# A graph attention layer on eight cores: score weights ahead of the bias row, masks ahead of the finish in units 0 and 1, output statistics of half 0 on ScalarE, the last store in two parts

## The chip, the cores and the metric

The kernel runs on the 8 cores of one Trainium2 chip, one batch element on each. A core has TensorE (PE, matrix products into PSUM), VectorE (DVE), ScalarE (ACT), GpSimd (POOL) and the queue engine SyncE (SP), which run by themselves and wait for each other through semaphores. The metric is the device time in microseconds of the slowest core of a run, as the median of several runs.

## The reference

For each batch element there are N = 2048 nodes with D = 256 features x and a 0/1 matrix of edges. The layer has four heads of width 64:

```python
h = einsum('nd,hde->hne', x, W)
weight[h,i,j] = leaky_relu(e_src[h,i] + e_dst[h,j], 0.01)    # e_src = h . a_src[0], e_dst = h . a_dst[0]
attention = softmax(where(adj == 0, -1e9, weight), axis=-1)
dst = attention @ h + bias
out = relu(dst) + h                                          # per head
out = (out - mean) / sqrt(var + 1e-6) * gamma + beta         # over the 64 columns of a head
y = layernorm(x + concat_heads(out), eps=1e-5)               # over all 256 columns
```

## The kernel before

**The method.** The exponential of a sum is a product, and leaky_relu has two slopes, so every weight is one of two products of a row factor and a column factor: the upper one where the sum is positive, the lower one where it is not. The kernel never builds the weights. It builds for each head two byte masks of the edges, "upper" and "lower", and multiplies them with the node features, which have been scaled by the column factor before (tiles Xh: high and low f16 parts of each of the two scaled copies). The two results are joined with the row factor afterwards.

**Units.** The work is cut into 8 units: 2 halves of 1024 rows times 4 heads, n = 4 * half + head. Each unit has 4 quarters q of its source nodes; this text calls two quarters a pair, so unit n has the pairs 2n and 2n + 1. Each pair passes through three stages:

- ScalarE compares (`compare_pair`, lines 385 to 404; for unit 0 `compare`, lines 370 to 383) and writes bytes into Us. Us holds two pairs: pair k may be compared when VectorE has made the masks of pair k - 2.
- VectorE makes the masks from Us and the edges Mt (`masks`, lines 621 to 636, instructions of lines 633 and 636) into one of three slots of GL. It waits for the compares of the pair, and for TensorE to be done with the pair three before.
- TensorE multiplies (`products`, lines 524 to 539): 256 matmuls for a pair, into one of two sets of accumulators.

When all of a unit's products are there, VectorE runs `unit(n)` (lines 662 to 676): the finish (lines 655 to 660) joins the parts, divides and adds h; then come the statistics of the head's layernorm (lines 668 to 676). ScalarE takes the square root (`unit_deviation`, line 409), VectorE inverts it (`unit_factors`, line 681), and GpSimd (`apply`, lines 320 to 332) normalises and adds the result into xr, which holds x and becomes y. Every engine works down its own list; nothing reorders it. On ScalarE the root of unit n - 2 stands between the two pairs of unit n (lines 439 to 443), so the second pair of unit n isn't compared before unit n - 2 has its statistics.

**Before the units.** ScalarE's queue loads the bias row and wc, the weights from which TensorE makes the score weights (line 475). VectorE copies those into We, TensorE makes the spread scores (line 484) and then the features of 16 tiles (line 492). The bias row is multiplied out to all partitions (line 469). The edges come as eight loads of 512 KB from GpSimd's queue; the scores of units 2 to 7 and x for the residual come on SyncE's. GpSimd makes most of the operands Xh (`operands`, lines 303 to 311), those of heads 1 to 3 while TensorE is at units 0 and 1. `mean_parts` (lines 704 to 714) makes a correction that only the last quarter of unit 0 needs.

**The tail.** The last unit's last pair is made in two groups of four row tiles (line 571), so that its finish can begin with the first (lines 832 to 857). The finished rows are stored in three parts (lines 288 to 290): half 0, and each group of half 1.

## Time and profile before

| | |
|---|---|
| median of 3 runs | 244.94 us (244.62 to 247.22) |
| the profiled execution | 243.76 us |
| its span, first to last instruction, slowest core (core 5) | 241.9 us |
| spans of the other cores | 237.6 to 241.3 us |
| busy: VectorE, TensorE, ScalarE, GpSimd | 198.9 (82%), 181.0 (75%), 175.9 (73%), 129.8 us (54%) |
| the chain that ended last | VectorE 54%, TensorE 34%, no cause shown 7%, DMA 3% |

No engine is busy throughout. The page's line of the chain follows the last instruction back, at each step to what released it. That VectorE has the largest share both of busy time and of the chain says where to look first, but what a moved instruction is worth is read from the stage in which it stands. All times of the trace here are of core 5 and are microseconds from the start of its span; the profiled execution took 1.9 us more than that span.

### The profile page before, as it was taken

The numbers are of one execution on the slowest core, as the hardware profiler recorded it, in microseconds if no ns is written. First come the engines' busy times: TensorE is split into PE (matmuls) and PEld (weight loads), VectorE is DVE, ScalarE is ACT, GpSimd is POOL, SyncE is SP. The second block draws the span as 40 slices with busy tenths as digits, with TensorE's granted clock in tenths as the row PEclk, the third lists the DMA queues.
The fourth block names the chain that finished last, engine by engine and source line by source line (L and its number), as shares of the span: only waits on it lengthen the run. The fifth ranks groups of instructions, "written<-read, shape, count | busy, mean of one in ns | idle before, by whom it ended". The sixth has DMA issues, their size and how long they took to land.

```text
span 241.9 us, 9420 instructions; the slowest of 8 cores (237.6 to 241.9 us)
## 1 busy us (share of the span) xinstructions
PE 181.0 (75%) x4300; PEld 170.7 (71%) x4300; DVE 198.9 (82%) x401; ACT 175.9 (73%) x166; POOL 129.8 (54%) x104
## 2 busy tenths in 40 slices
PE   6599929955857589939886988899599797995000
PEld 5458718954857489939886988899599796994000
DVE  2049988999219995999599999999996999999881
ACT  2419985886998089969992999999999996006320
POOL 1060007989999999910495960896492095452000
PEclk9689985799799979976979999999679999999655
DMA  5959999999992000003950020000000000000522
GB/s 91 311 68 76 77 88 86 89 93 123 111 129 77 3 3 3 5 1 74 269 186 3 5 77 16 3 5 3 3 3 3 3 7 3 3 5 0 173 93 93
DMA packets 7524, 14.89 MB, mean 62 GB/s; under 512 B 563, under 2 KB 5046, under 8 KB 7478
## 3 DMA queue, kind: packets, MB, share of 16 engines
q0 software_dynamic: 1152, 4.19, 20.8%
q1 hardware_dynamic: 6176, 9.77, 14.5%
q8 instruction: 35, 0.57, 1.0%
q10 hardware_dynamic: 150, 0.27, 0.6%
q14 instruction: 11, 0.09, 0.1%
HBM read 24.65 MB, written 2.16 MB: 111 GB/s over the span
## 4 chain that ended last, share of the span: by engine, by line
DVE 54%; PE 34%; issue 7%; DMA 3%; ACT 0%; ACTq 0%; DVEq 0%
DVE GL L636 10%; DVE GL L633 9%; PE acc L535 6%; PE acc L531 6%; PE acc L532 6%; PE acc L533 6%; DVE st L668 3%; DMA wc<-w_cols 3%; DVE acc L656 2%; DVE acc L658 2%; DVE st L686 2%; DVE hx L660 2%; DVE low L655 2%; PE acc L484 2%; PE acc L492 2%
## 5 line engine op out<-in xcount | busy, mean ns | idle before, releaser
L531 PE MATMUL acc<-Xh,GL 128*128 128x65 f16 x1024 | 145.0, 198 | 17.8 <-DVE GL L636 17.8
L535 PE MATMUL acc<-Xh,GL 128*128 128x65 f16 x1024 | 144.7, 199 | 8.6 <-issue 8.6
L533 PE MATMUL acc<-Xh,GL 128*128 128x65 f16 x1024 | 144.7, 199 | 2.5 <-issue 2.5
L532 PE MATMUL acc<-Xh,GL 128*128 128x65 f16 x1024 | 144.9, 200 | 1.5 <-issue 1.5
L531 PEld LDWEIGHTS acc<-Xh,GL 128*128 128x128 fp8e4 x1024 | 104.3, 102 | 21.6 <-DVE GL L636 16.9
L401 ACT ACTIVATE Us<-sB,sd 128x1024 fp8e4<-128x1024 f32 x84 | 112.0, 1449 | 0.0
L535 PEld LDWEIGHTS acc<-Xh,GL 128*128 128x128 fp8e4 x1024 | 104.0, 102 | 6.5 <-issue 6.5
L533 PEld LDWEIGHTS acc<-Xh,GL 128*128 128x128 fp8e4 x1024 | 104.4, 102 | 2.6 <-issue 2.6
L532 PEld LDWEIGHTS acc<-Xh,GL 128*128 128x128 fp8e4 x1024 | 103.5, 101 | 1.9 <-issue 1.9
L636 DVE SCALAR_TENSOR_TENSOR GL<-Us,Mt 128x2048 uint32<-128x2048 uint32 (+1 forms) x19 | 46.2, 2430 | 0.0
L396 ACT ACTIVATE Us<-sB,sd 128x1024 int32<-128x1024 f32 x28 | 30.6, 1140 | 19.0 <-DVE GL L636 15.3
L633 DVE TENSOR_TENSOR GL<-Us,Mt 128x2048 uint32<-128x2048 uint32 (+1 forms) x19 | 43.9, 2312 | 0.2
L309 POOL TENSOR_TENSOR Tt<-hb,Bx 128x520 f32<-128x520 f32 (+1 forms) x18 | 21.6, 1202 | 21.7 <-DVE Bx L787 20.5
L328 POOL TENSOR_TENSOR hx<-hx,lnM 128x512 f32<-128x512 f32 x7 | 9.7, 1389 | 35.1 <-DVE rs L681 35.1
L382 ACT ACTIVATE Us<-sB,sd 128x1024 fp8e4<-128x1024 f32 x16 | 20.9, 1417 | 6.1 <-DVE sd L605 6.1
L311 POOL TENSOR_TENSOR Xh<-Tt,Xh 128x520 f16<-128x520 f32 (+1 forms) x18 | 22.5, 1250 | 1.5
L655 DVE TENSOR_TENSOR low<-acc,rowf 128x520 f32<-128x520 f32 (+1 forms) x9 | 5.7, 630 | 17.0 <-PE acc L538 16.9
L331 POOL TENSOR_TENSOR hb<-hb,hx 128x512 f32<-128x512 f32 x7 | 18.7, 2676 | 0.5
L318 POOL TENSOR_TENSOR hb<-hb,betaB 128x512 f32<-128x512 f32 x8 | 10.3, 1288 | 14.9 <-DMA hb<-x 14.4
L310 POOL TENSOR_SCALAR Xh<-Tt 128x520 f16<-128x520 f32 (+1 forms) x18 | 16.6, 924 | 1.6
L330 POOL TENSOR_TENSOR hx<-hx,gammaB 128x512 f32<-128x512 f32 x7 | 14.8, 2116 | 0.5
L492 PE MATMUL acc<-We,GL 128*128 128x264 f32 x64 | 14.6, 388 | 0.0
(131 smaller groups left out, 211.9 us busy)
## 6 DMA issues: line engine op xcount, KB each, us to landing
Mt<-adj_cols POOLq DMA_DIRECT2D x8, 512.0 KB, 25.2
sB<-score_rows SPq DMA_DIRECT2D x6, 512.0 KB, 10.4
GL<-x_cols SPq DMA_DIRECT2D x4, 512.0 KB, 8.7
hb<-x SPq DMA_DIRECT2D x2, 1024.0 KB, 10.5
out<-hb SPq DMA_DIRECT2D x1, 1024.0 KB, 4.5
out<-hb SPq DMA_DIRECT2D x2, 512.0 KB, 3.3
wc<-w_cols ACTq DMA_DIRECT2D x1, 256.0 KB, 7.1
We<-w_rows SPq DMA_DIRECT2D x1, 256.0 KB, 8.3
```

What stands on the lines that cost most here:

```text
L309: chain(G.tensor_tensor(t, hb[:, ts, h, :], factors, ALU.mult))
L311: return G.tensor_tensor(lo, t, hi, ALU.subtract)
L382: return nc.scalar.activation(Us[:, q, :, c], sB[:, n % SCORE_SLOTS, :], ACT.Relu, bias=sd[:, h, 1, 4 * q + c:4 * q + c + 1], scale=1.0, s ...
L396: nc.scalar.activation(words, sB[:, n % SCORE_SLOTS, :], ACT.Relu, bias=sd[:, h, 1, 4 * (q + m):4 * (q + m) + 1], scale=1.0, saturate=True ...
L401: last = nc.scalar.activation(Us[:, q + m, :, c], sB[:, n % SCORE_SLOTS, :], ACT.Relu, bias=sd[:, h, 1, 4 * (q + m) + c:4 * (q + m) + c + ...
L492: last = nc.tensor.matmul(acc[:, t % 4, 0:WE], xT[:, t // 4, kb, t % 4 * P:(t % 4 + 1) * P], We[:, kb, 0:WE], start=(kb == 0), stop=(kb == ...
L531: nc.tensor.matmul(to[:, 0:E1], upper[:, :, c], v[:, 0:E1], start=first, stop=False, skip_group_check=True)
L532: nc.tensor.matmul(to[:, 0:E1], upper[:, :, c], v[:, E1:2 * E1], start=False, stop=False, skip_group_check=True)
L533: nc.tensor.matmul(to[:, E1:2 * E1], lower[:, :, c], v[:, 2 * E1:3 * E1], start=False, stop=False, skip_group_check=True)
L535: last = nc.tensor.matmul(to[:, E1:2 * E1], lower[:, :, c], v[:, 3 * E1:4 * E1], start=False, stop=(q == Q - 1 and c == 3), skip_group_che ...
L633: last = V.tensor_tensor(g, u, m, ALU.bitwise_and)
L636: V.scalar_tensor_tensor(l, u, 0xFFFFFFFF, m, ALU.bitwise_xor, ALU.bitwise_and).then_inc(gl_done, 1)
```

## The change

It has six parts. (1) ScalarE's queue issues the load of wc ahead of the bias row, and the matmul of the bias row moves on TensorE from ahead of the score weights to behind the spread scores; its copy on VectorE moves behind the spread scores too. (2) On ScalarE the three exponentials of `factors` stand behind compare (3, 2) of unit 0 instead of (3, 1). (3) On VectorE the copies of gamma and beta stand ahead of the masks of unit 0's quarter 2, and the masks of its quarter 3 ahead of `mean_parts`. (4) In units 0 and 1 the second masks of the next unit stand ahead of `unit(n)`. (5) The mean and variance of half 0's rows are made by ScalarE, with sums that it accumulates beside a copy and a square, instead of by VectorE; `unit_factors` of unit 6 stands between the last two masks, and the statistics of half 1's first three heads stand inside the first group of the last finish. (6) The last store goes out in two of two row tiles each.

```diff
@@ scalar
-            act.dma_start(const_rows[:, 0], bias.rearrange("(o h) e -> o (h e)", o=1)).then_inc(bias_in, 16)
             act.dma_start(wc[:], w_cols).then_inc(w_in, 16)
+            act.dma_start(const_rows[:, 0], bias.rearrange("(o h) e -> o (h e)", o=1)).then_inc(bias_in, 16)
...
-                    if (q, c) == (3, 1):
+                    if (q, c) == (3, 2):
                         factors()
...
                 compare_pair(n, 2)
+            junk = Xh[0][:].rearrange("p t e -> p (t e)").bitcast(F32)[:, 0:HT * D].rearrange("p (t d) -> p t d", d=D)
+            act.wait_ge(res, H)
+            for t in range(HT):
+                last = nc.scalar.activation(junk[:, t], xr[:, t, :], ACT.Copy, accum_out=nsum[:, t:t + 1])
+            last.then_inc(sum2, 1)
+            act.wait_ge(sum2, 1)
+            nc.scalar.activation(nmean[:], nsum[:], ACT.Copy, scale=-1.0 / D).then_inc(sum2, 1)
             unit_deviation(LAST - 1)
-            deviation(mv[:, :, 1], rs2[:], var2, std2, 1, epsO)
+            act.wait_ge(sum2, 2)
+            for t in range(HT):
+                last = nc.scalar.activation(junk[:, t], xr[:, t, :], ACT.Square, bias=nmean[:, t:t + 1], scale=1.0,
+                                            accum_out=ssum[:, t:t + 1])
+            last.then_inc(var2, 1)
+            act.wait_ge(var2, 1)
+            nc.scalar.activation(rs2[:], ssum[:], ACT.Sqrt, bias=epsO[:, 0:1], scale=1.0 / D).then_inc(std2, 1)
@@ tensor
-            pe.wait_ge(bias_in, 16)
-            pe.wait_ge(row_set, 1)
-            nc.tensor.matmul(acc[:, MISC, 0:D], one_row[:], const_rows[:, 0], start=True, stop=True).then_inc(bias_full, 1)
             pe.wait_ge(w_in, 16)
...
                 last.then_inc(sB_full, 1)
 
+            pe.wait_ge(bias_in, 16)
+            pe.wait_ge(row_set, 1)
+            nc.tensor.matmul(acc[:, MISC, 0:D], one_row[:], const_rows[:, 0], start=True, stop=True).then_inc(bias_full, 1)
             pe.wait_ge(we_in, 16)
@@ vector
+
+            take_spread(0)
             dve.wait_ge(bias_full, 1)
             V.tensor_copy(biasB[:], acc[:, MISC, 0:D]).then_inc(bias_set, 1)
-
-            take_spread(0)
...
             lower_operands(1)
-            masks(0, 2, 1)
             dve.wait_ge(consts_full, 1)
             V.tensor_copy(gammaB[:], acc[:, MISC, 0:D])
             V.tensor_copy(betaB[:], acc[:, MISC, D:2 * D]).then_inc(consts_set, 1)
+            masks(0, 2, 1)
+            masks(0, 3, 1)
             mean_parts()
-            masks(0, 3, 1)
...
             for n in range(LAST - 1):
-                unit(n)
-                masks(n + 1, 2, 2)
+                if n < 2:
+                    masks(n + 1, 2, 2)
+                    unit(n)
+                else:
+                    unit(n)
+                    masks(n + 1, 2, 2)
...
             masks(LAST, 2, 1)
+            unit_factors(LAST - 1)
             masks(LAST, 3, 1)
-            unit_factors(LAST - 1)
-            dve.wait_ge(res, H)
-            out_stats(0, 0, HT, 0, slice(0, D))
-            out_variance(0, HT, 1, mv, var2, 1)
-            out_factors(0, 0, HT, mv, rs2, std2, 1)
+            dve.wait_ge(std2, 1)
+            chain(V.reciprocal(rs2[:], rs2[:]))
+            V.tensor_tensor(nmr[:, 0], nmean[:], rs2[:], ALU.mult).then_inc(nm_done, 1)
 
             n, h = LAST, H - 1
-            dve.wait_ge(res, LAST)
-            out_stats(1, 0, HT, 0, slice(0, h * HO))
...
                 chain(last)
+                if g == 0:
+                    dve.wait_ge(res, LAST)
+                    out_stats(1, 0, HT, 0, slice(0, h * HO))
...
-            last.then_inc(y_last, 1)
+                if t % 2 == 1:
+                    last.then_inc(y_last, 1)
@@ sync
-            store(y_last, 1, HT + 4, 4)
+            store(y_last, 1, HT + 4, 2)
+            store(y_last, 2, HT + 6, 2)
```

On VectorE, from the first masks of unit 1 (into slot GL2) to the first masks of unit 2 (GL1), the list of before reads as follows. The rows with low, acc, rd and hx are the finish of unit 0, those with st and lnT its statistics.

```order
L633 TENSOR_TENSOR GL2<-Us,Mt 128x2048
L636 SCALAR_TENSOR_TENSOR GL2<-Us,Mt 128x2048
L655 TENSOR_TENSOR low<-acc,rowf 128x520
...
L676 TENSOR_SCALAR lnV<-lnT 128x8
L633 TENSOR_TENSOR GL0<-Us,Mt 128x2048
L636 SCALAR_TENSOR_TENSOR GL0<-Us,Mt 128x2048
L640 TENSOR_REDUCE guard<-hb 128x1 x2
L633 TENSOR_TENSOR GL1<-Us,Mt 128x2048
```

The second masks of unit 1 (GL0) now stand ahead of unit 0's finish, and those of unit 2 (GL2) ahead of unit 1's.

```order
L650 TENSOR_TENSOR GL2<-Us,Mt 128x2048
L653 SCALAR_TENSOR_TENSOR GL2<-Us,Mt 128x2048
L650 TENSOR_TENSOR GL0<-Us,Mt 128x2048
L653 SCALAR_TENSOR_TENSOR GL0<-Us,Mt 128x2048
L672 TENSOR_TENSOR low<-acc,rowf 128x520
...
L693 TENSOR_SCALAR lnV<-lnT 128x8
L657 TENSOR_REDUCE guard<-hb 128x1 x2
L650 TENSOR_TENSOR GL1<-Us,Mt 128x2048
L653 SCALAR_TENSOR_TENSOR GL1<-Us,Mt 128x2048
L650 TENSOR_TENSOR GL2<-Us,Mt 128x2048
```

On ScalarE the list of before ends, behind the last compares (Us), with the root of unit 6 (rs1), the root for half 0's rows (rs2) and their rescaling (hb).

```order
L401 ACTIVATE Us<-sB,sd 128x1024 x6
L409 ACTIVATE rs1<-lnV,epsH 128x8
L409 ACTIVATE rs2<-mv,epsO 128x8
L449 ACTIVATE hb<-hb,nmr,rs2 128x256 x8
L409 ACTIVATE rsh<-mvh,epsH 128x4
```

Eight copies with a sum and the mean now stand ahead of unit 6's root, and eight squares with a sum behind it.

```order
L405 ACTIVATE Us<-sB,sd 128x1024 x6
L451 ACTIVATE Xh0,nsum<-hb 128x256 x8
L454 ACTIVATE nmean<-nsum 128x8
L413 ACTIVATE rs1<-lnV,epsH 128x8
L458 ACTIVATE Xh0,ssum<-hb,nmean 128x256 x8
L462 ACTIVATE rs2<-ssum,epsO 128x8
L466 ACTIVATE hb<-hb,nmr,rs2 128x256 x8
```

## Rows read from the trace of the kernel before

**Rows 1.** The page, part 2: granted TensorE clock in tenths, 40 slices of 6.05 us.
```profile
PEclk9689985799799979976979999999679999999655
```

**Rows 2.** Waits: engine, line, what it waited for, us in total, times, longest.
```profile
DVE low L655 <- PE acc L538: 16.9, 4, 9.7
...
PE acc L535 <- issue: 8.6, 4, 3.8
```

**Rows 3.** Windows, unit 3: length, busy us and instructions by engine, granted clock, DMA share, GB/s.
```profile
141.94:160.61 18.67, 17.23 (x521) 16.99 (x522) 18.16 (x36) 18.67 (x17) 9.57 (x5) 1.00 0.09 32
```

**Rows 4.** Timeline (start, us, engine, line, names, shapes, idle before), ScalarE queue, start.
```profile
1.26 0.36 ACTq L366 DMA_DIRECT2D wc<-w_cols  x1
```

**Rows 5.** Timeline, TensorE, start of the program and before unit 0.
```profile
8.44 1.87 PE L475 MATMUL acc<-ac,wc 128*128 128x4 f32 x8 [3.68 <-DMA wc<-w_cols]
...
39.76 2.07 PE L515 MATMUL acc<-const_rows,one_row 1*128 1x256 f32 x4
```

**Rows 6.** Timeline, VectorE, units 0 to 3.
```profile
49.10 0.41 DVE L707 TENSOR_SCALAR hf<-acc 128x256 f32<-128x256 f32 x1
...
53.17 1.21 DVE L633 TENSOR_TENSOR GL<-Us,Mt 128x1024 uint32<-128x1024 uint32 x1
...
71.89 0.70 DVE L655 TENSOR_TENSOR low<-acc,rowf 128x520 f32<-128x520 f32 x1 [9.73 <-PE acc L538]
...
79.38 3.26 DVE L633 TENSOR_TENSOR GL<-Us,Mt 128x2048 uint32<-128x2048 uint32 x1
...
90.65 2.71 DVE L636 SCALAR_TENSOR_TENSOR GL<-Us,Mt 128x2048 uint32<-128x2048 uint32 x1
95.95 0.70 DVE L655 TENSOR_TENSOR low<-acc,rowf 128x520 f32<-128x520 f32 x1 [2.60 <-PE acc L538]
...
102.57 3.25 DVE L633 TENSOR_TENSOR GL<-Us,Mt 128x2048 uint32<-128x2048 uint32 x1
...
107.95 0.19 DVE L681 RECIPROCAL rs<-rs 128x8 f32<-128x8 f32 x1
...
118.90 0.70 DVE L655 TENSOR_TENSOR low<-acc,rowf 128x520 f32<-128x520 f32 x1 [2.89 <-PE acc L538]
...
132.41 0.19 DVE L681 RECIPROCAL rs<-rs 128x8 f32<-128x8 f32 x1
```

**Rows 7.** Timeline, ScalarE, mask compares of units 1, 2, 4 and 7.
```profile
56.41 2.19 ACT L396 ACTIVATE Us<-sB,sd 128x1024 int32<-128x1024 f32 x2 [2.80 <-DVE GL L636]
...
85.74 2.20 ACT L396 ACTIVATE Us<-sB,sd 128x1024 int32<-128x1024 f32 x2 [5.93 <-DVE GL L636]
...
132.52 2.20 ACT L396 ACTIVATE Us<-sB,sd 128x1024 int32<-128x1024 f32 x2 [4.31 <-DVE GL L636]
...
193.07 2.20 ACT L396 ACTIVATE Us<-sB,sd 128x1024 int32<-128x1024 f32 x2 [0.19 <-DVE GL L636]
...
209.54 0.30 ACT L409 ACTIVATE rs<-lnV,epsH 128x8 f32<-128x8 f32 x1 [6.33 <-DVE lnV L676]
```

**Rows 8.** Timeline, ScalarE, accumulator read of a sum, and the rescaling of half 0.
```profile
10.29 0.19 ACT L426 ACTIVATION_READ_ACCUMULATOR GL<-GL 128x1 f32 x1
...
219.24 4.06 ACT L449 ACTIVATE hb<-hb,nmr,rs 128x256 f32<-128x256 f32 x8 [1.50 <-DVE nmr L701]
```

**Rows 9.** Timeline, GpSimd, last addition of unit 6.
```profile
217.91 1.28 POOL L331 TENSOR_TENSOR hb<-hb,hx 128x512 f32<-128x512 f32 x1
```

**Rows 10.** Timeline, VectorE, tail.
```profile
219.22 2.18 DVE L686 BATCH_NORM_STATS2 st<-hb 128x6 f32<-128x192 f32 x8
221.43 0.43 DVE L655 TENSOR_TENSOR low<-acc,rowf 128x260 f32<-128x260 f32 x1
```

**Rows 11.** Line 531: durations in ns (min/median/max), first and last start.
```profile
L531 PE MATMUL acc<-Xh,GL x1024: 190/193/262, 43.6 to 220.4; 128*128 128x65 f16 x171
```

**Rows 12.** DMA issues: out and in, queue, count, KB each, median us to landing.
```profile
out<-hb SPq DMA_DIRECT2D x1, 1024.0 KB, 4.5
out<-hb SPq DMA_DIRECT2D x2, 512.0 KB, 3.3
```

More of the change, by code:

```diff
@@ L43 @@
 OUT_STEPS = 4
-FIRST_STORES = 16 * 3
+FIRST_STORES = 16 * 4
 class Steps:
@@ L143, in fast_pass @@
         st2 = sb("st2", [P, HT, 12])
-        mv = sb("mv", [P, HT, 2])
+        nsum = sb("nsum", [P, HT])
+        nmean = sb("nmean", [P, HT])
+        ssum = sb("ssum", [P, HT])
         mvt = sb("mvt", [P, HT, 2])
@@ L219, in fast_pass @@
         res = sem("res")
+        sum2 = sem("sum2")
         var2 = sem("var2")
@@ L364, in _ @@
         def _(act):
+            act.dma_start(wc[:], w_cols).then_inc(w_in, 16)
             act.dma_start(const_rows[:, 0], bias.rearrange("(o h) e -> o (h e)", o=1)).then_inc(bias_in, 16)
-            act.dma_start(wc[:], w_cols).then_inc(w_in, 16)
             for i, src in ((1, gamma), (2, beta)):
```

## The prediction

> **What bounds the kernel now.** I read the views in this order. The page's shares and its chain say that VectorE is busy for 82% of the span and is the largest part of the chain, with TensorE next; so the question is how the two hand work to each other. The waits [rows 2] show that VectorE itself sits idle for 16.9 us in four waits for the last product of a unit, 9.7 of them in one. Then I went to the timelines. On VectorE [rows 6] the reader sees the 9.73 us of idle time before the finish of unit 0 at 71.89, and that the masks into which TensorE and ScalarE run next (79.38) stand behind that finish. On ScalarE [rows 7] the compares wait 2.80, 5.93 and 4.31 us for masks up to 132.52; from there they run back to back, six pairs in 193.07 - 132.52 = 60.55 us, 10.1 us each with the roots, and the wait ahead of the last pair is 0.19. So up to unit 3 the three engines wait in turn for each other, and from 132.52 ScalarE is the bound with VectorE just keeping up. Behind 203.2 (209.54 - 6.33) ScalarE is nearly idle, and the tail is VectorE alone.
>
> Below, Ak is the compare of pair k, Mk its masks, Pk its products, Un the finish and statistics of unit n.
>
> **Start (part 1).** The load of wc goes out one issue earlier, 0.36 us [rows 4], and TensorE waited for it until 8.44 [rows 5]: a gain of 0.4, perhaps 0.6. Against it the bias row's matmul, which lay in that wait, now lies between the spread scores and the features. It is half of the L515 row, 2.07 / 2 = 1.0 us [rows 5]; that row ran mostly at the half clock of 1.2 GHz (slices of 8 and 5 tenths around it), while the place it moves to has 8 and 9 tenths [rows 1], so 0.5 us is nearer. Bounds: gain 0.6, loss 0.7. I take 0. The later copy on VectorE waits with the features anyway.
>
> **Unit 0 (parts 2 and 3).** The exponentials move behind one more compare, which falls into ScalarE's wait for the sums that they read; nothing is lost, and the last compare of unit 0 isn't on the path. `mean_parts` took 53.17 - 49.10 = 4.1 us [rows 6]. Without it in front, the masks of quarter 3 end at 56.4 - 4.1 = 52.3, and A3, which waited for them until 56.41, starts when A2 ends, at 56.41 - 2.80 = 53.6 [rows 7]. The correction of `mean_parts` comes 3 us later, at 56.4, while unit 0's last quarter is multiplied in the last part of the stretch up to 71.89: hidden. If ever TensorE is there by 56, up to 3 us would show.
>
> **Units 0 and 1 (part 4).** With 10.1 us a pair A3 ends at 63.7 and A4 at 73.8. M3 needs A3 and P0, and took from 79.38 to the start of A5 at 85.74, 6.3 us with GpSimd working beside it; it now runs from 63.7 to 70.0, inside the 9.73 us of idle time. U0 starts at 71.9 as before and ends at 79.4. A5 stands behind the root of unit 0, so it starts at 79.8 and not at 85.74. VectorE's next work, the guard and M4, took from 85.7 to 90.65 + 2.71 = 93.4, so ends at 79.4 + 7.7 = 87.1 now. M5 waits for A5 until 79.8 + 10.1 = 89.9: an added wait of 2.8 us, and U1 is queued behind it, though its products can be there at 71.9 + 2 x 8.6 = 89.1 (a unit of 521 matmuls is 17.23 us at full clock [rows 3]). M5 took 107.95 - 102.57 = 5.4, so U1 starts at 95.3; it started at 95.95. The gain comes behind it: from U1's start to the end of M7 it was 132.41 - 95.95 = 36.5 us, of which 5.4 was M5 and 2.89 a wait for TensorE [rows 6]. Both go: 36.5 - 5.4 - 2.9 = 28.2, and M7 ends at 123.5 instead of 132.4. **Gain 8.9 us.** The others must keep up. TensorE: P2 to P5 end at 71.9 + 4 x 8.6 = 106.3, and U2 begins at 95.3 + 6.6 + 8.1 = 110.0, 3.7 later; P6 ends by 118.6, 4.9 before P7 can start. ScalarE: A6 to 100.0, the root of unit 1 at 101.9 to 102.2, A7 to 112.3, A8 to 122.4, 1.1 before A9. So A9 starts at 123.5, where it started at 132.52, and the stretch up to 203.2 is carried over as it is, since ScalarE's 10.1 us a pair set it. Bounds of this part: 10.5, if VectorE's masks meet GpSimd less; 5, with the stalls of the first rival.
>
> **Tail (part 5), at the times of before.** The eight copies with a sum cost between 8 x 0.51 (L449: 4.06 us for eight) and 8 x (0.51 + 0.19) with the accumulator read [rows 8], 4.1 to 5.6 us, and fit from 203.2 to unit 6's root at 209.54. The squares follow from 209.8 to between 213.9 and 215.4; the root, and the 1.5 us that VectorE took from root to nmr [rows 8], give 215.8 to 217.3. The finish of group 0 also needs its products. The last matmul begins at 220.4 [rows 11]; group 1 has 132 of them at 33 ns [rows 3], 4.4 us, so group 0 is done at 216.4. It can start at 216.6 (middle of the ScalarE bounds, just behind TensorE) instead of 221.43 [rows 10]: 4.8 us. The statistics of half 1's three heads, 2.18 us [rows 10], come back inside group 0, where ScalarE's root hides at most a little of them. They need GpSimd's unit 6, which ended at 219.2 [rows 9] and gets its factors earlier now; they stand some 4 us behind 216.6, so it isn't late. **Gain 2.6 us**, bounds 1.9 and 2.8. The rescaling of half 0 (4.06 us) then lies at about 217 to 221 on ScalarE, ahead of the root of group 0, which is needed behind the moved statistics: hidden. If they were not moved there, it would cost 1 to 2 us.
>
> On these 16 small instructions the Trainium skill speaks against the change: "VectorE: DVE Perf Modes", The TRN2 errata, says that an instruction of ScalarE pays a fixed extra latency however small it is, and gives 224 cycles plus one per element, 0.40 us for 256 as an estimate from that page. The trace's L449 is dearer, 0.51 us each; by the page's figure the squares would end at 213.0 and TensorE would set the start, by the trace's upper bound ScalarE does, for 0.8 us of difference.
>
> **Store (part 6).** A store of 1 MB took 4.5 us and one of 512 KB 3.3 [rows 12], 0.6 us for each 256 KB. The last store is half as large, so it lands up to 0.6 us earlier; if the first half is still in its way, nothing. I take 0.5.
>
> **Sum.** 0 + 8.9 + 2.6 + 0.5 = 12.0 us. The profiled execution took 243.76, so 231.8; the median is 1.2 us above that execution, so **232.9 us**.
>
> **Rivals.**
> 1. The middle gives part back. TensorE stood still for 8.6 us in four pauses of up to 3.8 us that no wait explains [rows 2], while transfers were running. P6 starts 9 us earlier, among the loads of x for the residual, and has 4.9 us to spare; two pauses of 3.8 would push P7 by 2.7. And VectorE follows ScalarE so closely (0.19 us ahead of the last pair) that masks which meet GpSimd more often slow the later units by about 1 us in two of them. Together 4 to 5 us: 237.
> 2. The tail gains little: the accumulated sums cost more than 0.7 us each, say 1.0, so that the squares end at 217.8 and the finish starts at 219.7. Gain 1.7 - 2.2 = -0.5, and the store's half gains nothing: 244.94 - 8.9 + 0.5 = 236.5.
> 3. The swap doesn't do what it says: M3 isn't ready before unit 0's products are, because A3 is held up. Then U0 waits for M3. With A3 where it was (66.3) M3 ends at 72.6, 0.7 us late, and everything behind follows by 0.7; for the gain to fall to half, A3 would have to end 4 us later still. That time is 237 too. Against it: A3's only wait was for the masks that now come earlier.
> 4. Slower. The bias row's matmul lay between TensorE's first matmuls and wc; without it TensorE is idle from about 4.1 until wc is there. The clock was granted at 6 tenths in the second slice and 8 in the third [rows 1], so it rose during the spread scores. If after the longer pause it stays at 1.2 GHz through the features, their 64 matmuls take 1.8 us a tile in place of the 0.8 to 0.9 at which VectorE takes them, 16 tiles, about 15 us. It decides from the point where the half clock lasts beyond 13 of the 16 tiles: 244.94 - 12.0 + 15 = 248. Against it: the run of matmuls during which the clock rose is unbroken in the new order as well.
>
> Beside rival 4, the Trainium skill, "TensorE: Matmul & The Clock Gate", The HAM clock gate, says that the clock is at half by default and after idleness and returns with sustained work. By that rule the same work brings the clock back at the same point, which agrees with the rise in the third slice and is why rival 4 has little weight.
>
> **Chances.** The forecast, 230 to 235: 0.66. Rival 1: 0.17. Rival 2: 0.09. Rival 3: 0.03. Rival 4: 0.03. No measurable change, by causes that I don't see: 0.02. The predicted time is the forecast's, 232.9. With every part at its better bound the gain is 0.6 + 10.5 + 2.8 + 0.6 = 14.5, so 230.4; single executions differ by about 1 us, so the range begins at 229.5. It reaches up to 238.0, which takes in most of rivals 1 and 2. A change of under 1% (2.4 us) can't be told from none here. Faster by more: 0.94; within: 0.03; slower: 0.03.
>
> **What would show it.** In the profile of the changed kernel: no idle time of 9 us before the first L672, and M3 (L650, L653) inside it; A5 near 80 and A9 near 123.5; an idle of 2 to 3 us on VectorE ahead of M5; U1 close to its old time; ScalarE back to back from A9; the squares at about 0.5 to 0.7 us each; the finish of the last group 0 about 4.8 us closer to the end of the compares. Wrong would be: the start of the features moved by more than 1 us, new pauses of TensorE in unit 3 so that U3 waits for it, or a wait of VectorE for rs2.

## The result, and the profile after

The changed kernel takes **236.76 us** (median of 4 runs, 236.12 to 237.19) against 245.09 us (4 runs, 244.62 to 247.22) of the kernel before beside it: a ratio of 0.964, interval 0.958 to 0.970. The profiled execution took 236.12 us, its slowest core, now core 3, a span of 234.3. Of the 12.0 us forecast 8.3 came by the medians and 7.6 by the profiled executions. The time lies inside the range, but outside the forecast's own 230 to 235: it is there because the range was made to take in rival 1, at whose 237 it stands.

The page of the changed kernel, busy time by engine and the granted clock; the clock of before is in [rows 1]:

```profile
PE 180.6 (77%) x4300; PEld 169.9 (72%) x4300; DVE 196.7 (84%) x385; ACT 182.8 (78%) x199; POOL 141.9 (61%) x104
...
PEclk9679995699589999999599998599889999799755
```

VectorE's and TensorE's work is what it was, within 2.2 us; the time came out of waiting. GpSimd has the same instructions and is busy for 12.1 us more (129.8 before). It has nothing new to do; its instructions stand in VectorE's way longer, and VectorE's in its. That is the line to remember from here on.

VectorE of the changed kernel, units 0 to 4, to be laid beside [rows 6]. L650 and L653 are the masks, the first L672 of each unit its finish, L662 a look at the edges; in brackets the idle time before:

```profile
63.73 2.60 DVE L650 TENSOR_TENSOR GL<-Us,Mt 128x2048 uint32<-128x2048 uint32 x1 [1.69 <-ACT Us L405]
...
72.81 0.70 DVE L672 TENSOR_TENSOR low<-acc,rowf 128x520 f32<-128x520 f32 x1 [3.85 <-PE acc L555]
...
106.64 3.04 DVE L650 TENSOR_TENSOR GL<-Us,Mt 128x2048 uint32<-128x2048 uint32 x1
109.60 2.71 DVE L653 SCALAR_TENSOR_TENSOR GL<-Us,Mt 128x2048 uint32<-128x2048 uint32 x1
112.23 0.69 DVE L672 TENSOR_TENSOR low<-acc,rowf 128x520 f32<-128x520 f32 x1
...
117.47 2.29 DVE L650 TENSOR_TENSOR GL<-Us,Mt 128x2048 uint32<-128x2048 uint32 x1
119.68 2.28 DVE L653 SCALAR_TENSOR_TENSOR GL<-Us,Mt 128x2048 uint32<-128x2048 uint32 x1
...
132.93 0.69 DVE L672 TENSOR_TENSOR low<-acc,rowf 128x520 f32<-128x520 f32 x1
...
140.24 3.29 DVE L650 TENSOR_TENSOR GL<-Us,Mt 128x2048 uint32<-128x2048 uint32 x1
143.46 3.34 DVE L653 SCALAR_TENSOR_TENSOR GL<-Us,Mt 128x2048 uint32<-128x2048 uint32 x1
147.58 1.61 DVE L662 TENSOR_TENSOR seen<-seen,Mt 128x1024 uint32<-128x1024 uint32 x1
...
157.43 0.70 DVE L672 TENSOR_TENSOR low<-acc,rowf 128x520 f32<-128x520 f32 x1 [1.90 <-PE acc L555]
```

M3 stands in the idle time ahead of unit 0's finish, which shrank from 9.73 to 1.69 + 3.85. The finish of unit 1 (95.1) and that of unit 3 (132.9) stand where they were forecast (95.3 and 133.0), but that of unit 2 does not: it was forecast at 110.0 and comes at 112.23. The finish of unit 4, forecast at 160.6 - 8.9 = 151.7, comes at 157.43. In the windows from the start of U3 to the end of M9 one sees why. Changed kernel, core 3, then the kernel before, core 5 (length, then busy us and instructions of PE, PEld, DVE, ACT, POOL, granted clock, DMA share, GB/s):

```profile
132.93:146.84 13.91, 8.63 (x256) 8.38 (x256) 13.59 (x25) 10.23 (x10) 11.18 (x8) 0.91 0.10 40
```

```profile
141.94:151.80 9.86, 8.46 (x256) 8.33 (x256) 9.54 (x24) 9.86 (x9) 1.23 (x1) 1.00 0.16 57
```

The same block of VectorE's list takes 13.9 us in place of 9.9, and GpSimd is busy beside it for 11.2 us in place of 1.2. GpSimd comes late, as its timeline in the changed kernel shows:

```profile
110.26 3.05 POOL L315 TENSOR_TENSOR Xh<-Tt,Xh 128x520 f16<-128x520 f32 x1
120.81 10.04 POOL L322 TENSOR_TENSOR hb<-hb,betaB 128x512 f32<-128x512 f32 x4 [7.50 <-DMA hb<-x]
130.93 2.97 POOL L332 TENSOR_TENSOR hx<-hx,lnM 128x512 f32<-128x512 f32 x1
...
137.84 1.04 POOL L332 TENSOR_TENSOR hx<-hx,lnM 128x512 f32<-128x512 f32 x1
```

In the kernel before:

```profile
102.53 1.15 POOL L311 TENSOR_TENSOR Xh<-Tt,Xh 128x520 f16<-128x520 f32 x1
118.06 5.36 POOL L318 TENSOR_TENSOR hb<-hb,betaB 128x512 f32<-128x512 f32 x4 [14.39 <-DMA hb<-x]
```

Its last operands are ready at 113.3 and no longer at 103.7. In the idle time before, GpSimd had VectorE out of its way; now the masks run beside it. The x for the residual may only be loaded behind these operands and behind the four maxima of VectorE (the guard rows). In the kernel before, the maxima came last: on core 5 they ended at 110.35 and x was issued at 110.38. In the changed kernel, on core 3, they end at 104.96 and it is the operands that come last: x is issued at 113.40. The order is the same on all eight cores of each. So x comes 3 us later while VectorE's units 2 and 3 stand 7 to 9 us earlier, and the additions, which ran beside the finish of unit 2, meet looks and masks: they take 10.04 us and not 5.36. Behind them the end of unit 0's application and all of unit 1's, which had ended 1.2 us into U3, fall into U3 and M9.

The Trainium skill, "SBUF — State Buffer", Who interferes with whom, says that a VectorE instruction with two inputs in SBUF contends with a GpSimd instruction that reads SBUF, and that the one which issues second stands still until the other is done. The trace agrees in direction: an instruction of the masks takes 2.28 us alone (at 119.68, while GpSimd waits for x) and 3.29 to 3.38 us beside GpSimd; GpSimd's last instruction of an operand (L315) takes 1.15 us alone and 3.05 beside VectorE.

**By stages.** The cores of the changed kernel differ by 6.2 us in span, so I compare means over the eight cores, taken from each core's timeline at the reciprocal in the finish (L674), as distances between units. Where a run's stages are given below, they are of its one profiled execution.

| us, mean of 8 cores | U0 at | U0-U1 | U1-U2 | U2-U3 | U3-U4 | U4-U6 | U6-group 0 | group 0-1 | group 1-end | span |
|---|---|---|---|---|---|---|---|---|---|---|
| before | 72.7 | 23.4 | 23.0 | 23.5 | 18.7 | 41.5 | 17.4 | 7.0 | 12.6 | 239.9 |
| changed | 71.7 | 23.1 | 16.8 | 23.5 | 21.5 | 40.9 | 13.6 | 9.2 | 12.1 | 232.3 |

So the middle (U0 to U6) gave 130.2 - 125.7 = 4.5 us where 8.9 were forecast; U6 to the end, from 37.1 to 34.9, gave 2.1 of 3.1; the start 0.9, where 0 was forecast. Most of what the middle is short of lies in two places: U1 to U2, forecast at 110.0 - 95.3 = 14.7 us and 16.1 to 17.1 on each of the eight cores, and U3 to U4, 2.8 us longer than before.

The tail of the changed kernel on ScalarE, sum, square and root of half 0 (a row each of eight), and on VectorE the first finish of the last unit, to be read with [rows 8, 10]:

```profile
197.50 0.39 ACT L451 ACTIVATE Xh<-hb 128x256 f32<-128x256 f32 x1
197.80 0.18 ACT L451 ACTIVATION_READ_ACCUMULATOR Xh<-hb 128x1 f32 x1
197.89 0.40 ACT L451 ACTIVATE Xh<-hb 128x256 f32<-128x256 f32 x1
...
204.14 0.49 ACT L458 ACTIVATE Xh<-hb,nmean 128x256 f32<-128x256 f32 x1
...
208.21 0.30 ACT L462 ACTIVATE rs<-ssum,epsO 128x8 f32<-128x8 f32 x1
```

```profile
207.28 2.07 DVE L653 SCALAR_TENSOR_TENSOR GL<-Us,Mt 128x1024 uint32<-128x1024 uint32 x1
209.28 0.19 DVE L845 RECIPROCAL rs<-rs 128x8 f32<-128x8 f32 x1
209.50 0.78 DVE L846 TENSOR_TENSOR nmr<-nmean,rs 128x8 f32<-128x8 f32 x1
212.20 0.43 DVE L672 TENSOR_TENSOR low<-acc,rowf 128x260 f32<-128x260 f32 x1 [1.93 <-PE acc L555]
216.25 2.18 DVE L703 BATCH_NORM_STATS2 st<-hb 128x6 f32<-128x192 f32 x8
```

The sums follow each other every 0.40 us and the squares every 0.49, read included. nmr is there at 210.3, and the finish waits for TensorE alone.

### The profile page after: what moved, and what is told of

Read it like the earlier page. It is cut to its first block, busy times and chain, and to the rows that moved or that the text cites. A ratio compares the mean times of both kernels' runs of the same rounds, so it can differ in the third digit from the quotient of the medians.

```text
span 234.3 us, 9437 instructions; the slowest of 8 cores (228.1 to 234.3 us)
## 1 busy us (share of the span) xinstructions
PE 180.6 (77%) x4300; PEld 169.9 (72%) x4300; DVE 196.7 (84%) x385; ACT 182.8 (78%) x199; POOL 141.9 (61%) x104
## 3 DMA queue, kind: packets, MB, share of 16 engines
q0 software_dynamic: 1152, 4.19, 21.7%
## 4 chain that ended last, share of the span: by engine, by line
DVE 52%; PE 32%; issue 6%; ACT 4%; DMA 3%; SPq 0%; DVEq 0%
DVE GL L653 10%; DVE GL L650 10%; PE acc L552 6%; PE acc L548 6%; PE acc L549 6%; PE acc L550 6%; DMA GL<-x_cols 3%; ACT Us L405 3%; DVE seen L662 3%; DVE st L685 3%; PE acc L498 3%; PE acc L509 2%; DVE acc L673 2%; DVE acc L675 2%; DVE hx L677 2%
## 5 line engine op out<-in xcount | busy, mean ns | idle before, releaser
L548 PE MATMUL acc<-Xh,GL 128*128 128x65 f16 x1024 | 144.4, 198 | 14.7 <-DVE GL L653 14.7
L548 PEld LDWEIGHTS acc<-Xh,GL 128*128 128x128 fp8e4 x1024 | 104.2, 102 | 17.3 <-DVE GL L653 13.5
L653 DVE SCALAR_TENSOR_TENSOR GL<-Us,Mt 128x2048 uint32<-128x2048 uint32 (+1 forms) x19 | 46.9, 2470 | 0.0
L650 DVE TENSOR_TENSOR GL<-Us,Mt 128x2048 uint32<-128x2048 uint32 (+1 forms) x19 | 43.3, 2282 | 4.2 <-ACT Us L405 4.1
L315 POOL TENSOR_TENSOR Xh<-Tt,Xh 128x520 f16<-128x520 f32 (+1 forms) x18 | 27.1, 1507 | 1.5
L332 POOL TENSOR_TENSOR hx<-hx,lnM 128x512 f32<-128x512 f32 x7 | 11.6, 1664 | 23.5 <-DVE rs L698 23.3
L386 ACT ACTIVATE Us<-sB,sd 128x1024 fp8e4<-128x1024 f32 x16 | 20.8, 1415 | 6.0 <-DVE sd L622 6.0
L314 POOL TENSOR_SCALAR Xh<-Tt 128x520 f16<-128x520 f32 (+1 forms) x18 | 21.7, 1206 | 1.6
L322 POOL TENSOR_TENSOR hb<-hb,betaB 128x512 f32<-128x512 f32 x8 | 15.0, 1872 | 8.1 <-DMA hb<-x 7.5
L335 POOL TENSOR_TENSOR hb<-hb,hx 128x512 f32<-128x512 f32 x7 | 16.8, 2394 | 0.5
L509 PE MATMUL acc<-We,GL 128*128 128x264 f32 x64 | 14.7, 389 | 0.0
L509 PEld LDWEIGHTS acc<-We,GL 128*128 128x128 f32 x64 | 12.0, 190 | 2.6 <-issue 0.3
L334 POOL TENSOR_TENSOR hx<-hx,gammaB 128x512 f32<-128x512 f32 x7 | 12.9, 1839 | 0.6
## 6 DMA issues: line engine op xcount, KB each, us to landing
sB<-score_rows SPq DMA_DIRECT2D x6, 512.0 KB, 12.5
```

Source lines behind the costliest of these rows:

```text
L314: chain(G.tensor_scalar(hi, t, 1.0, 0.0, ALU.mult, ALU.add))
L315: return G.tensor_tensor(lo, t, hi, ALU.subtract)
L509: last = nc.tensor.matmul(acc[:, t % 4, 0:WE], xT[:, t // 4, kb, t % 4 * P:(t % 4 + 1) * P], We[:, kb, 0:WE], start=(kb == 0), stop=(kb == ...
L548: nc.tensor.matmul(to[:, 0:E1], upper[:, :, c], v[:, 0:E1], start=first, stop=False, skip_group_check=True)
L650: last = V.tensor_tensor(g, u, m, ALU.bitwise_and)
L653: V.scalar_tensor_tensor(l, u, 0xFFFFFFFF, m, ALU.bitwise_xor, ALU.bitwise_and).then_inc(gl_done, 1)
```

## The experiments

All ratios are to the kernel before, run beside on the same chip. That one took 247.07 us beside the kernels with the swap alone, without it, without part 5 and without part 1; 245.04 beside the repeat, the late roots and the two with GpSimd relieved; 243.90 beside those without the early masks, with x in two steps and with the factors back; 245.56 beside the last. So times can be compared within such a group, and ratios between them.

**The swap alone, and all but the swap.** The one is the kernel before with part 4, the other the changed kernel without it:

```diff
-                unit(n)
-                masks(n + 1, 2, 2)
+                if n < 2:
+                    masks(n + 1, 2, 2)
+                    unit(n)
+                else:
+                    unit(n)
+                    masks(n + 1, 2, 2)
```

> The kernel before with part 4 alone: the second masks of the next unit stand ahead of the finish in units 0 and 1. Theory A (the swap itself makes the gain of the middle, and a part of it is lost again because GpSimd's work falls on VectorE's): A3 stays at 56.4, M3 ends near 72.7, so unit 0's finish starts 0.8 us late, and the fifth masks leave the stretch behind unit 1's finish; about 8 us less some 4 us of contention, 4 to 5 us in all: 240 to 241.5 us. Theory B (the middle's gain needs the earlier masks of unit 0, part 3, because otherwise M3 isn't hidden): under 1.5 us, 243.5 to 245.

> The changed kernel without part 4: the finish stands first in every unit again, all else as changed. Theory A: the gain of the middle goes, 4 to 5 us over the changed kernel's 236.8: 241 to 242. Theory B (parts 1 to 3 carry it): 236.5 to 238.

Measured: 241.19 us, 0.976 (0.971 to 0.981) with the swap alone; 242.51 us, 0.981 (0.975 to 0.987) without it. U0 to U6 is 125.4 us with the swap alone and 130.3 without it, against 125.7 and 130.2 in the two kernels. So the whole gain of the middle is part 4's, and U6 to the end (37.0 and 34.9) belongs to parts 5 and 6. By stages the parts add up; by the times the two save 5.9 and 4.6 us, 10.4 together against 8.3, which is within the intervals.

**Without part 5, without part 1, without the early masks.** Each is the changed kernel with one part put back; in the first the statistics of half 0 are VectorE's again (the store stays in two), in the third the copies of gamma and beta and `mean_parts` stand where they were:

```diff
+            masks(0, 2, 1)
             dve.wait_ge(consts_full, 1)
             V.tensor_copy(gammaB[:], acc[:, MISC, 0:D])
             V.tensor_copy(betaB[:], acc[:, MISC, D:2 * D]).then_inc(consts_set, 1)
-            masks(0, 2, 1)
+            mean_parts()
             masks(0, 3, 1)
-            mean_parts()
```

> The changed kernel without part 5: VectorE makes the statistics of half 0 again, the factors of unit 6 and half 1's statistics stand where they stood; the last store stays split. From the last finish of a whole unit to the end the changed kernel took 36.4 us against 38.4 before. Theory A: part 5 is 1.5 us of that, so 238.3, 237.5 to 239. Theory B: part 5 has its full 2.6 us and something else in the tail cost 1 us: 239 to 240.

> The changed kernel without part 1: the bias row is loaded and multiplied first again. In the changed kernel wc landed after 3.2 us instead of 7.1, and the features began 1.4 us earlier on the mean of the cores, but not on the slowest, which waited for x. Theory A: the slowest core decides and gains nothing, 236 to 237.5. Theory B: the mean decides, 238 to 238.8.

> The changed kernel with the masks of pairs (0,2) and (0,3) and the mean chain back in the order of before (the copies of gamma and beta between the two masks, the mean chain ahead of the fourth). Theory A, the prediction's: the early masks carry nothing of their own after the swap, because TensorE is supplied by the second pair of unit 1 and not by the first masks of unit 0: ratio to the kernel before within 0.005 of the changed kernel's (0.964 to 0.970), reciprocals of units 0 and 1 within 0.5 us of it. Rival: the masks of unit 0 start TensorE's work of units 0 and 1 earlier and are worth 0.8 us (one VectorE chain of the mean, 7 instructions) or more: ratio above 0.972, with the reciprocal of unit 0 later by 0.8 us and all later ones with it.

Measured, without part 5: 240.08 us, 0.968 (0.961 to 0.975), with U6 to the end at 36.7 and not 34.9. So part 5 is worth 1.8 us and the store some 0.3, the rest of the 2.1; the ratios, whose intervals overlap, don't resolve it, but this stage is 36.7 to 37.1 in the four kernels without part 5 and 34.4 to 35.1 in the ten with it.

Without part 1: 239.64 us, 0.970 (0.965 to 0.975), with U0 at 73.2. The ratio alone shows nothing, but the traces of all fourteen kernels do. The first matmul of the features begins at 14.8 to 16.5 us on the mean of the cores in the four without part 1, and at 13.2 to 14.5 in the ten with it; U0 is at 72.7 to 74.7 (mean 73.4) and at 70.6 to 72.8 (71.9). Three of the four lack parts 2 and 3 as well, so the 1.5 us at U0 are part 1's only as far as this one run (73.2) and the one without part 3 (72.2) say. The start of the features, which those parts can't touch, is part 1's.

Without part 3: 236.67 us, 0.9675 (0.962 to 0.973), U0 to U6 125.4. A3 is held up for 2.06 us again, and the finish of unit 0 waits for TensorE anyway. Part 3 carries nothing that can be measured.

**The changed kernel once more, and with late roots.** The second has the roots of units 0 and 1 behind the second compares of units 2 and 3 (`LATE_ROOTS` is 4):

```diff
                 compare_pair(n, 0)
-                if n >= 2:
+                if n >= LATE_ROOTS:
                     unit_deviation(n - 2)
                 compare_pair(n, 2)
+                if 2 <= n < LATE_ROOTS:
+                    unit_deviation(n - 2)
```

> The changed kernel as it is, on the chip of the three that follow: the ratio of the first measurement, 0.964, again, 0.960 to 0.970.

> The changed kernel with the roots of units 0 and 1 behind the second pair of compares of units 2 and 3, no longer between the two pairs. In the changed kernel ScalarE waited 4.7 us for unit 0's statistics and 2.9 for unit 1's there, and VectorE 2.4 for the fifth compare. Theory A (these waits pass from ScalarE through VectorE to the end): A5 starts near 75 instead of 79.7, M5 follows M4 without a wait, 2 to 3 us faster than the changed kernel, ratio 0.953 to 0.957. Theory B (VectorE, slowed by GpSimd, is the bound of units 1 to 3 whatever ScalarE does, and time won goes into contention): 0 to 1 us, ratio 0.960 to 0.966.

Measured: 238.34 us, 0.9705 (0.963 to 0.978), for the changed kernel once more, just above the range expected, and 236.09 us, 0.962 (0.954 to 0.970), with late roots. Without the added wait of M5, U0 to U1 falls from 23.0 to 20.8. Beside the repeat on the same chip, U2 to U4 takes 46.1 us for 45.1, and U0 to U6 124.4 for 126.1: of 2.2 us gained ahead of unit 1, 0.9 is given back in units 2 and 3, and 1.7 are left at U6. The time is 2.25 us shorter, with intervals that overlap. (U2 to U3 alone, 23.5 in the changed kernel and 25.3 here, is no sign of a give-back: the repeat without the edit has 25.1.) So neither theory holds in full: the ratio is theory B's, the gain is nearer to theory A's.

**GpSimd relieved, before and after.** GpSimd prepares the operands of heads 0 and 1 only, and the products of heads 2 and 3 use head 1's. This leaves out that preparation, so heads 2 and 3 aren't computed as the reference has them; x can be loaded earlier too, 8 to 16 us in the changed kernel, where the maxima are then what it waits for again. The lines that go with it, for the products and for the load of x, are not shown.

```diff
-            for h in range(1, H):
+            for h in range(1, 2):
                 for g in range(2):
```

> The kernel before with GpSimd relieved: it prepares the operands of heads 0 and 1 only, and the products of heads 2 and 3 use head 1's, so those heads aren't computed as the reference has them; the work of the other engines keeps its size. Theory A (contention with GpSimd costs VectorE in units 1 to 3, more after the change than before): the masks of units 1 and 2 fall from 5.4 to 6.3 to 4.5 us, but VectorE's idle time takes most of it, 2 to 3 us faster than before, ratio 0.988 to 0.992. Theory B (no part for GpSimd): within 1 us, ratio 0.996 to 1.004.

> The changed kernel with GpSimd relieved in the same way (operands of heads 0 and 1 only, heads 2 and 3 multiply with head 1's). Theory A: the 3.9 us that the middle fell short come back: x is loaded some 9 us earlier, M6 takes 4.5 us and not 5.6, ratio to before 0.943 to 0.950, so the distance between the two relieved kernels is 11 us or more against the 8.3 of the two whole ones. Theory B (the loss lies in TensorE's pauses and in ScalarE): the distance stays at 8 to 9 us, ratio 0.960 to 0.967.

Measured: 238.52 us, 0.974 (0.967 to 0.981) for the kernel before so relieved, 234.34 us, 0.9595 (0.950 to 0.969) for the changed one. The distance between the two is 4.2 us: not the 11 of theory A, and not the 8 to 9 of theory B either. The kernel before gained far more than I expected: its U0 to U2 fell from 46.4 us to 38.5, so that a good part of the time there went with GpSimd's work, and relief and swap go for the same time. What stands is the place. With the relief, the block from U3 to the end of M9 in the changed kernel (core 3) is back to what it was before the change, busy time of GpSimd and all:

```profile
127.83:137.66 9.83, 8.46 (x256) 8.34 (x256) 9.51 (x24) 9.83 (x9) 1.23 (x1) 1.00 0.19 57
```

U3 to U4 is 18.7 us on each of the eight cores, as in the kernel before, and not 21.5; U0 to U6 falls by 4.5 to 121.1. So GpSimd's late work is what took back the gain in unit 4. The edit takes away operands and moves the load of x at once, so it doesn't part these two.

**x in two steps.** The second half of x is loaded behind the compares of unit 4, some 20 us later:

```diff
...
+            load_x(0)
             for n in range(5, UNITS):
                 load_scores(n)
+            load_x(1)
```

> The changed kernel with the second half of x loaded behind the score rows of unit 7, that is behind the compares of unit 4, near 125 us, and not beside the first half at 113 us. Theory T: TensorE's pauses without a wait in unit 3 (4.3, 3.8 and 4.2 us at one place on three cores, 1.2 to 2.6 us at other places on the others) come from its own instructions arriving late while the queues carry 2 MB of x. Then the first MB lands in half the time (4 to 5 us after its issue and not 7.5), the pauses of unit 3 shrink to under 2 us on every core, the distance from unit 2's to unit 3's reciprocal falls from 23.5 to 21 us or less, the residual work of GpSimd starts 2 to 3 us earlier, and the kernel is 1 to 2 us shorter (ratio 0.957 to 0.962), unless the pauses come again with the second MB near 127 us. Theory G: the loss in units 3 and 4 is VectorE against GpSimd alone; the distance from unit 2 to unit 4 (44.9 us) stays within 0.7 us and the ratio at 0.964 to 0.970.

Measured: 237.48 us, 0.974 (0.966 to 0.982). The first MB didn't land sooner (5.5 to 10.1 us after its issue over the eight cores, 5.6 to 8.2 before the edit), U2 to U4 is 45.4 against 44.9, and TensorE has the pauses of unit 3 still: 3.1 us on core 0, 3.9 on core 4. At 136 to 147, with the second load on its way or just landed, TensorE pauses for 0.8 to 2.2 us on five cores at a place where the changed kernel paused for 0.5 on two. Theory T's first half failed, with the landing that was to be faster; its proviso, that the pauses come again with the second MB, came true.

**The last factors back behind the last masks.**

```diff
-            unit_factors(LAST - 1)
             masks(LAST, 3, 1)
+            unit_factors(LAST - 1)
```

> The changed kernel with the reciprocal of unit 6's deviations back behind the last masks. In the changed kernel that reciprocal releases GpSimd's last application while VectorE makes the last masks, which take 2.07 us beside it, and TensorE stands about 1.06 us before the last 128 products. Theory K (contention in the tail): with the reciprocal behind them the masks take 1.1 to 1.3 us, TensorE's gap goes, and the first tail group's reciprocal comes 0.6 to 1.0 us earlier relative to unit 6's (13.6 us now, 12.6 to 13.0 then); the application ends 1 us later, still ahead of the statistics that read it, and the kernel is 0.4 to 1.0 us shorter (ratio lower by 0.002 to 0.004). Rival: the application is what the first group's statistics wait for, and what is gained on the masks is lost there: distance to the end unchanged, within 0.3 us.

Measured: 235.76 us, 0.9643 (0.959 to 0.970). The ratio is that of the changed kernel, so the time doesn't resolve the edit; the stages do. The second instruction of the last masks takes 1.22 us and not 2.07 on every core, and TensorE's wait for it, 0.9 us on four cores of the changed kernel, is on none. U6 to group 0 is 13.2 us; it is 13.5 to 13.7 in the changed kernel, its repeat and the six others that have part 5 with the factors early. The size, 0.4 us, is below theory K's 0.6 to 1.0: four cores now have 12.5 to 12.6 and four 13.8. The granted clock parts them: from 192 to 204 it is 1.00 throughout on cores 2, 3, 6 and 7, and falls to between 0.59 and 0.76 for 4 us on cores 0, 1, 4 and 5. In the changed kernel too, the cores with the gap (0, 2, 4, 7; 13.4 to 13.5) had the full clock, and those without it (1, 3, 5, 6; 13.8 to 13.9) a dip such as 0.57 for 4 us. So the edit gives 0.9 us on a core at full clock, and nothing where a dip makes TensorE too late to notice the masks. The last kernel below bears this out: 12.5 us on three cores and 13.8 on five.

**The pieces together.** Late roots, factors back (both as above, not shown again), and the first two of the four maxima, 2.3 us, ahead of unit 0's finish and no longer behind it:

```diff
...
                     masks(n + 1, 2, 2)
+                    if n == 0:
+                        largest(0)
+                        largest(1)
                     unit(n)
...
```

> The changed kernel with three edits together: the roots of units 0 and 1 behind the second compares of units 2 and 3; the first two of the four absolute maxima (2.3 us) ahead of unit 0's finish, where VectorE idles 3.9 to 4.8 us, and not behind it; and the reciprocal of unit 6's deviations behind the last masks. Theory A, by the stages as measured: the late roots and the earlier maxima take 2.3 us or more out of units 0 to 1, the tail 0.4 us, but the unit 3 pause and GpSimd's work in unit 4 then give most of the first back as they did with the late roots alone: ratio 0.955 to 0.962, 234.0 to 236.0 us, with the distance from unit 0 to unit 3 at 60 to 62.5 us (63.4 in the changed kernel). Rival B: TensorE is the bound of units 0 to 4 once its pauses are counted, so that only the tail's 0.4 us remain: ratio 0.961 to 0.966, and the distance from unit 0 to unit 3 unchanged within 0.5 us.

Measured: **234.43 us**, 0.954 (0.948 to 0.960), the fastest that computes what the reference has; the interval is near the changed kernel's (0.958 to 0.970) and overlaps it, so that it is better than that one is likely and not shown. U0 to U3 is 60.8 us (63.3), U3 to U4 still 21.7, as theory A had it. VectorE and then TensorE of this kernel on core 3, in unit 3:

```profile
122.57 3.39 DVE L656 SCALAR_TENSOR_TENSOR GL<-Us,Mt 128x2048 uint32<-128x2048 uint32 x1
134.13 0.70 DVE L675 TENSOR_TENSOR low<-acc,rowf 128x520 f32<-128x520 f32 x1 [8.17 <-PE acc L558]
```

```profile
129.62 0.22 PE L551 MATMUL acc<-Xh,GL 128*128 128x65 f16 x1 [5.71 <-issue]
```

VectorE, no longer late, now stands 8.17 us for TensorE, which paused for 5.71 us with no wait. The next 3.5 us then run at a granted clock of 0.54 on average, near the lower level.

## Why the prediction was right, and where not

- **Start, 0.** The term was mis-sized. It counted 0.4 to 0.6 us for wc's earlier issue, but wc landed 3.2 us after its issue and no longer after 6.4 (means of the cores). TensorE's wait went over to x, 3.55 us ahead of L498 in the changed kernel, and the bias row took 0.69 us behind the spread scores. On the slowest core the features begin at 16.04 against 15.87, which looks like the 0; on the mean of the cores they begin 1.5 us earlier, more than the 1 us that the prediction named as a sign of being wrong, though to the good, and U0 comes 0.9 us earlier. Rival 4 didn't come: the third slice has 7 tenths and the following three 9.
- **Unit 0.** A3 at 53.66 (forecast 53.6), M3 in the idle time, `mean_parts` hidden: right, though part 3 isn't needed for it.
- **Units 0 and 1, gain 8.9.** Up to U1 each time of the chain held: A5 79.69 (79.8), the added wait of M5 2.38 (2.8), U1 95.12 (95.3). The next ones hold only at their end. U2 came at 112.23 and not at 110.0: with GpSimd still at its operands, unit 1's statistics, the look and M6 (5.7 us, forecast with 4.5) were longer. M7 then took 4.5 us and not 6.7, because GpSimd stood waiting for x, and A9 came at 122.82 (123.5). So A9 was met because two misses cancel, which is luck.
- **Behind A9, nothing lost.** This is the step that failed openly: "the stretch up to 203.2 is carried over as it is, since ScalarE's 10.1 us a pair set it". ScalarE waited for 3.51 us again ahead of A11 at 146.84, for masks. This miss and the one at U2 have the same source: VectorE's block durations were carried over, 4.5 us for M6 and 9.9 us for U3 and M9, and they are GpSimd's as much as VectorE's. From the end of M7 (121.9) to U4 (157.4) VectorE needed 35.5 us and not 28.2, so 7.3 us on the slowest core went back: 1.5 in the looks and M8, 4.0 in U3 and M9, 1.8 behind them. These last are TensorE's: it had stood 4.65 us for M9, and between 146.84 and 157.43 its granted clock was 0.79, where it had been 1.00 in the same stretch before. The mean of the cores keeps 4.5 of the 8.9.
- **Tail, gain 2.6.** Part 5 gave 1.8, just under its bound of 1.9. The exchange inside the groups was right (+2.2 us between the groups), and so was that TensorE sets the start. The sums were dearer in the forecast than on the chip, 0.51 to 0.70 us against 0.40 and 0.49, which changed nothing. Missing is what the edit did to the last masks: the factors between them released GpSimd onto M(7,3), 2.07 us in place of 1.22, and TensorE stood for it or had lost clock, so group 0 began 3.8 us earlier relative to U6 and not 4.8. With the factors back, cores at full clock have 17.4 - 12.5 = 4.9. By the figure of the Trainium skill, "VectorE: DVE Perf Modes", The TRN2 errata, from which the prediction estimates 0.40 us for 256 elements, the sums were priced right and the squares 0.09 too low.
- **Store, 0.5.** Two of 256 KB landed in 2.7 us, two of 512 KB had taken 3.3; the end came 0.5 earlier behind group 1, and beside the run without part 5 the two stores are worth some 0.3.
- **Rival 1** named both causes, with chance 0.17: TensorE's pauses in unit 3 and VectorE meeting GpSimd more often. Its size, 4 to 5 us, is the one measured (8.9 - 4.5 = 4.4), but it was added up otherwise: 2.7 us for pauses that push P7 and 2 for contention. The relieved kernels show contention to be the larger part, 2.8 us in unit 4 alone, and the 2 us of U1 to U2 lie where no pause stands; the pauses are hidden behind it and come forward where VectorE is freed, as the last kernel shows. That rival 1 came out at the measured 237 is in part luck.

**Open.** On cores 0, 2 and 7 of the changed kernel M7 ends at about 125 and U3 to U4 stays 18.7; on the others the lateness falls into U3 and M9. One thing parts them: on these three the four additions take 5.2 us as before, on the others 9.3 to 9.8, and U2 to U4 is 44.1 us against 45.4. Over the nine kernels with the swap, all of GpSimd's work and x in one step, all 18 cores with short additions have 18.7 for U3 to U4, and 38 of the 54 others have more than 19.5. What decides whether the additions meet the masks on a core was seen, not explained.

## What to carry to other kernels

When work is moved out of an idle stretch, ask which second engine had that stretch to itself: a block's duration that was read beside an idle neighbour is not a property of the block. Here an earlier mask pair slowed GpSimd's operands until they and not the maxima held back a load, and additions and an application fell onto VectorE's next masks. Before a stage is "carried over as it is", list what runs beside it before and after the shift, and look whether a factor or semaphore that is given earlier sets another engine loose on the path.

## What the runs showed of the hardware

- TensorE's pauses without a wait have fixed places in its own list: of the 550 of 0.8 us or more in the fourteen kernels (eight cores each), all but 4 stand behind 337, 465, 592, 719, 847, 1614, 1741, 1869, 1996, 2124, 2252 or 2380 recorded matmuls, 127 to 128 apart or a multiple of that. They last up to 7.9 us and appear where transfers run (DMA share 0.42 to 0.99 around the one of 5.71 us; over the pause and the 3 us ahead of it at least 0.2 for all but 2 of the 550). The page of the profile counts the transfers of instructions by themselves (packets, MB, share of the 16 engines; changed kernel):

```profile
q8 instruction: 35, 0.57, 1.0%
```

  The Trainium skill, "Runtime: NRT & Kernel Launch", Instruction fetch mechanics, says that an engine refills its instructions in blocks of 256 by a DMA queue of its own. 128 matmuls with their 128 weight loads are 256, and 0.57 MB in 35 are 16 KB each. The traces have the times of these transfers too: 528 of the 550 pauses end 1.2 to 1.7 us after such a 16 KB transfer has ended. For the pause of 5.71 us it ran from 127.12 to 128.06, and TensorE went on at 129.62. So these pauses end with the arrival of TensorE's instructions. That the block is late because of the other transfers fits the places; no run tried it by itself. By the same section of the Trainium skill the cost of a block's boundary is mostly hidden; here it is not while the queues are full.
- On ScalarE the read of the accumulator adds nothing to the pace: 0.40 us from sum to sum with rows of 0.40 and 0.18 that overlap, and 0.49 for squares with a bias per partition.
- Where GpSimd and VectorE meet, GpSimd can lose more than half its pace: its L315 went from 1.15 to 3.05 us beside VectorE, its four additions from 5.36 to 10.04.
